# GpSimd waits at every second tile for the landing of the results ahead

**Trace summary.** How to read it: one execution, slowest core, us unless ns; L and a number is a source line. 1 busy time by engine, 2 the same in 40 slices (tenths; PEclk the granted TensorE clock), 3 DMA queues, 4 the chain that set the end, 5 groups by cost and what they waited for, 6 DMA issues and landing times.

```text
span 1055.6 us, 22521 instructions
## 1 busy us (share of the span) xinstructions
PE 851.1 (81%) x6345; PEld 741.6 (70%) x6345; DVE 643.9 (61%) x1309; ACT 500.0 (47%) x1215; POOL 666.2 (63%) x593
## 2 busy tenths in 40 slices
PE   4348996899798999989998578998958958874983
PEld 3347995897587877877787355887857848863973
DVE  4876354423597988998899987887942502310332
ACT  4436653483445546464555055645234524431441
POOL 3576777678687883465686465456756565755562
PEclk9999998999899999999999679999986979996997
DMA  8415333832254211541121321423222225732773
GB/s 287 129 50 114 81 76 92 190 77 72 57 133 112 51 43 37 121 105 35 38 61 26 105 62 31 88 59 66 52 56 63 62 75 107 176 92 59 191 191 132
DMA packets 170488, 96.44 MB, mean 91 GB/s; under 512 B 137712, under 2 KB 154406, under 8 KB 169604
## 3 DMA queue, kind: packets, MB, share of 16 engines
q1 hardware_dynamic: 152420, 59.29, 24.3%
q0 software_dynamic: 17952, 35.71, 11.4%
HBM read 25.77 MB, written 52.35 MB: 74 GB/s over the span
## 4 chain that ended last, share of the span: by engine, by line
PE 22%; DVE 12%; issue 11%; DMA 11%; SPq 9%; POOL 9%; ACT 2%; POOLq 0%; ACTq 0%; DVEq 0%
PE bank L977 7%; POOL x_sorted L586 6%; DMA x_sorted<-hl,slots_all 5%; PE bank L960 5%; SPq L469 4%; POOL y_pairs L603 2%; PE bank L848 2%; DVE prod L1165 2%; PE bank L875 2%; DMA y_in<-y_pairs 2%; PE bank L862 2%; DMA xsT<-x_sorted 2%; SPq L473 2%; DVE prod L1176 2%; SPq L466 1%
## 5 line engine op out<-in xcount | busy, mean ns | idle before, releaser
L603 POOL DMA_INDIRECT y_pairs<-y_sb,tile_ids x305 | 359.0, 1177 | 213.7 <-issue 133.6
L764 ACT ACTIVATE h_f<-bank,b_cols 128x256 f32<-128x256 f32 (+1 forms) x736 | 263.8, 437 | 295.8 <-PE bank L960 293.3
L586 POOL DMA_INDIRECT x_sorted<-hl,slots_all x256 | 298.6, 1166 | 161.0 <-issue 81.8
L977 PE MATMUL bank<-w_sb,h_f 128*128 x2440 | 323.0, 284 | 1.7 <-ACT h_f L764 1.6
L977 PEld LDWEIGHTS bank<-w_sb,h_f 128*128 128x128 f32 x2440 | 297.8, 197 | 7.9 <-issue 3.1
L960 PE MATMUL bank<-xsT,w_hl 128*128 128x256 f16 (+1 forms) x2208 | 255.5, 266 | 56.4 <-DMA xsT<-x_sorted 51.5
L960 PEld LDWEIGHTS bank<-xsT,w_hl 128*128 x2208 | 197.7, 102 | 91.4 <-issue 64.7
L1430 DVE TENSOR_TENSOR y_sb<-bank,tile_ids 128x256 f32<-128x256 f32 (+1 forms) x184 | 68.7, 374 | 217.2 <-PE bank L977 215.9
L1211 DVE TENSOR_TENSOR prod<-score,qkv 128x2304 f32<-128x2304 f32 x32 | 81.6, 2551 | 0.2
L1165 DVE TENSOR_TENSOR prod<-qkv 128x2304 f32<-128x2304 f32 x32 | 81.4, 2551 | 0.2
L971 PE MATMUL bank<-b_hl,ones_b 128*128 x184 | 48.4, 263 | 37.9 <-DVE y_sb L1430 37.4
(11 more groups left out here) (159 smaller groups left out, 853.3 us busy)
## 6 DMA issues: line engine op xcount, KB each, us to landing
y_in<-y_pairs SPq DMA_DIRECT2D x28, 512.0 KB
x_sorted<-no_rows SPq DMA_DIRECT2D x7, 720.0 KB, 4.5
y_pairs<-y_sb,tile_ids POOLq DMA_INDIRECT x305
x_sorted<-hl,slots_all POOLq DMA_INDIRECT x256
x_sorted<-no_rows SPq DMA_DIRECT2D x56, 72.0 KB, 1.6
x_sb<-in_L_attn_x SPq DMA_DIRECT2D x3, 1024.0 KB, 6.3
out<-x_sb SPq DMA_DIRECT2D x3, 1024.0 KB
xsT<-x_sorted SPq DMA_TRANSPOSE x184
```

The costliest lines, as they stand in the source:

```text
L586: pool.indirect_dma_start(out=x_sorted[p], out_offset=bass.IndirectOffsetOnAxis(ap=slots_all[:, at:at + 1], axis=0), in_=hl[:, c % 2, i // ...
L603: pool.indirect_dma_start(out=y_pairs, out_offset=bass.IndirectOffsetOnAxis(ap=tile_ids[:, t.n % IDS, i, 0:1].bitcast(U32), axis=0), in_=y ...
L764: ins = act.activation(h_part(t, b)[:, k, :], bank[h_banks.uses[u][0]][:, k * t.slots:(k + 1) * t.slots], ACT.Gelu, bias=b1_cols[:, bass.d ...
L977: ins = pe.matmul(into[:, half, :], h_part(t, c // t.per)[:, c % t.per, half * P:(half + 1) * P], w2_flat[:, bass.ds((e * HC + c) * D, D)] ...
```

**Starting point.**

| | before |
|---|---|
| time, median of 3 runs (lowest to highest) | 1057.84 us (1055.01 to 1062.6) |
| profiled execution: its own time, its span | 1057.4 us, 1055.6 us |
| TensorE busy | 851.1 us (81%) |
| VectorE busy | 643.9 us (61%) |
| GpSimd busy | 666.2 us (63%) |
| ScalarE busy | 500.0 us (47%) |
| scatters to y_pairs (L603) | 305, 359.0 us busy, 1177 ns mean |
| scatters to x_sorted (L586) | 256, 298.6 us busy, 1166 ns mean |
| mean granted clock of TensorE | 0.924 |

**Computes.**

```python
def _L0_ffn_ref(x, Wg, bg, W1, b1, W2, b2):
    xt = x.reshape(-1, 128)
    scores = jax.nn.softmax(xt @ Wg + bg, axis=-1)
    topk_probs, topk_idx = jax.lax.top_k(scores, 2)
    h = jax.nn.gelu(jnp.einsum('nd,edh->enh', xt, W1) + b1[:, None, :], approximate=False)
    eo = jnp.einsum('enh,ehd->end', h, W2) + b2[:, None, :]
    sel = jnp.take_along_axis(jnp.transpose(eo, (1, 0, 2)), topk_idx[:, :, None], axis=1)
    return jnp.einsum('nk,nkd->nd', topk_probs, sel)      # reshaped to x

x = x + 0.5 * ffn(layernorm(x))
x = x + attention(layernorm(x))     # 16 heads, window of 9 positions back
x = x + 0.5 * ffn(layernorm(x))
```

**Patch.** Ahead of the scatter of tiles 2, 4, 6 and so on, GpSimd waits until every scatter of the tile just ahead (t.n - 1) has landed. y_moves(place, n) is the count that the semaphore of that place has when all tiles below n are done.

```diff
                 for t in ALL_TILES:
                     pool.wait_ge(ids_loaded[t.n % IDS], (t.n // IDS + 1) * DMA)
                     pool.wait_ge(y_ready, t.n + 1)
+                    if t.n and t.n % 2 == 0:
+                        pool.wait_ge(y_scattered[(t.n - 1) % IDS], y_moves((t.n - 1) % IDS, t.n))
                     carry_waits(pool)
                     for i in range(t.halves):
                         pool.indirect_dma_start(
```

**Predicted.** GpSimd's one fixed order of scatters was taken to hold back later results and the next part's x_sorted rows. 29 exposed waits, 55 us, less about 17 us taken back, gave +38 us: 1096 us, between 1068 and 1135.

**Outcome.** Run time went up by 9.1%.

| | before | with the change |
|---|---|---|
| time, median of 10 runs (lowest to highest) | 1058.12 us (1053.52 to 1062.91) | 1154.63 us (1149.9 to 1159.19) |
| profiled execution: its own time, its span | 1057.4 us, 1055.6 us | 1154.21 us, 1152.4 us |

The ratio is 1.0911, with a 95% interval of 1.0881 to 1.0941: 96 us slower, and outside the predicted range of 1068 to 1135 us. Ratios here leave out executions that the chip ran in a slower state, so a ratio can differ a little from that of the medians beside it.

A forecast was written before the change was run, and what follows sets the result against it.

The forecast's parts named there:

- The price of a wait: Where GpSimd runs back to back, each added wait costs about 1.9 us; 91 would be 173 us if all were exposed.
- Four stretches named as exposed: Exposed waits: 9 around 150 to 200 us, 6 at 843 to 861, 8 at 886 to 935, 6 in the last part; 55 us.
- "Most are not" exposed: Most of the 91 added waits cost nothing, hidden by GpSimd's slack beside TensorE's wide tiles and by the result buffers.
- a slack of 1.2 us a pair: At wide tiles, GpSimd needs 5.2 us of TensorE's 6.4 us a pair; with the wait 7.1 us, a deficit of 0.7.
- the ring of eight result buffers: Across the kernel, the eight result buffers hide the deficit for a while; with TensorE's pace they take back about 17 us.
- The strongest way to the other side: Fewer scatters in flight let xsT loads (chain waits 3.00 and 7.17 us) land sooner: about 1045 us; faster by over 1% 0.07.

**Why the prediction had the side right and the size wrong.**

The main cause of the 96 us: GpSimd issues every scatter of the kernel in one fixed order, and at 71 of the 91 new waits it stands still until its own last scatter has landed, for 151.9 us in all. Only about a third of this is won back later, and its last tile starts 97.5 us later than before. With 90 such waits aimed three tiles back the kernel took 1055.82 us (ratio to before 1.0017). With no landing awaited, but GpSimd kept busy for 1.84 us ahead of 75 of the same tiles, it took 1157.27 us, against 1154.63 us with the change. The gaps ahead of the even tiles, which are those with the new wait, then grew by 147.3 us where the change adds 142.8, and the last tile started 99.4 us late instead of 97.5. So neither the waits as instructions nor the drained queue cost anything that shows: lost time of GpSimd is enough for the whole loss.

Step by step. The slip of a tile is by how much later its first scatter starts with the change than without it; times are those of the kernel before.

- **The price of a wait, about 1.9 us (2.20 against 0.30 us of gap).** Right in the common case, with gaps of 2.16, 2.25 and 2.21 us, and near in the mean, 2.1 us at the 71. It missed the long ones: a landing of 4.13 us at 165.06, and in the last part gaps of 4.65, 4.95 and 6.88 us. The Trainium skill, "DMA: Bandwidth & Descriptors", section "Anatomy of one DMA — SWDGE (gpsimd) path", gives a DMA issued by GpSimd a fixed cost of about 2.0 us plus bytes over 436 GB/s; for one scatter of 64 KB that makes an estimate of 2.15 us. The trace comes near it for most of them, with a median of 2.4 us to landing and a least of 2.1, and disagrees for its longest, 6.9 us.
- **Four stretches named as exposed, with 29 waits and 55 us.** 26 waits there had a price, of 65.0 us together. At 150 to 200 us it was 5 waits and 11.6 us (9 waits forecast, 17 us), at 843 to 861 us 5 waits and 8.5 us (6 and 11), at 886 to 935 us 6 waits and 13.6 us (8 and 15), and in the last part 10 waits and 31.2 us (6 and 11). The first three were sized too high and the last much too low, by the long landings just named and by four more waits; that their sum comes near is partly luck.
- **"Most are not" exposed.** This is the step that failed. Outside these stretches the forecast had nothing; 45 waits had a price there, 86.9 us together, 32 of them between 200 and 760 us. From tile 24 to tile 112 (about 188 to 760 us) the slip grew by 36.8 us. With the change at tiles 44 to 112 alone the kernel lost 20 to 30 us. The forecast's ground was a slack of 1.2 us a pair, TensorE's 6.4 us less four scatters of 1.29 us, read where TensorE has its wide tiles at 137.88 and 141.09 us. GpSimd had no slack at that very place:

```profile
137.36 0.98 POOL L603 DMA_INDIRECT y_pairs<-y_sb,tile_ids  x1 [0.30 <-issue]
...
139.93 0.98 POOL L603 DMA_INDIRECT y_pairs<-y_sb,tile_ids  x1 [0.30 <-issue]
...
142.63 0.98 POOL L603 DMA_INDIRECT y_pairs<-y_sb,tile_ids  x1 [0.30 <-issue]
```

  These are the first scatters of tiles 8, 9 and 10 in the kernel before. The result of tile 8 was made at 131.46 us, 5.9 us before its scatter: GpSimd was behind and ran back to back, and each wait from tile 6 to tile 14 cost the full 1.8 to 2.1 us. The budget for a pair also left out the 256 scatters of rows that share GpSimd's order with the 305 of results. Of the 75 even tiles that directly follow another tile in this order, 54 have a gap of no more than 0.32 us ahead of them in the kernel before. The profile had the sign of it in the attention too: a scatter of results takes 1177 ns in the mean where the plain one takes 0.98 us, and 30 of the 35 that took over 1.5 us lie between 280 and 760 us.
- **17 us taken back by "the ring of eight result buffers" and TensorE's pace.** The size and the cause were wrong. About 54 us were taken back, in GpSimd's own time: 27.5 us in the gaps ahead of odd tiles, 17.4 us in other gaps, 9.5 us in shorter scatters. The ring doesn't show as the cause: with 12 places instead of 8 the changed kernel took 1167.0 us (ratio to before 1.096, 1.086 to 1.106), and with 16 places for the ids 1151.0 us (1049.61 us with these places and no wait), so neither recovers anything worth the name. Where GpSimd did have slack, the arithmetic held: between tiles 28 and 32, with gaps of 0.41 to 2.17 us before, the slip grew by 0.9 us a pair, where the forecast had a deficit of 0.7.
- **The strongest way to the other side, fewer scatters in flight and so quicker loads of xsT.** It did not show: TensorE waited 90.6 us for xsT instead of 51.5.

The sum: 65.0 + 86.9 - 54.4 = 97.5 us of slip, against 55 - 17 = 38 us forecast. The waits held to be free make up more than the 59 us missed; 10 us more come from the named stretches, and 37 us more than forecast were taken back.

What stays open: by how much each way passes GpSimd's lateness on (rows of the next part behind results, the loads of y_pairs at the end of a part, VectorE's wait for a buffer) was not taken apart. The chain that ended last shows the first, with TensorE's wait at the start of the second part going from 5.97 to 13.78 us. The counts above come from one trace of each kernel. TensorE's mean granted clock also fell, from 0.924 to 0.892, and its busy time rose from 851.1 to 872.0 us with the same instructions; with GpSimd kept busy instead it was 0.896 and 872.7 us. So the lower clock comes with GpSimd's lost time whether or not landings are awaited. What share it has of the 96 us the runs don't tell.

**What to carry to other kernels.**

Where an engine issues DMAs in a fixed order, look for waits for its newest one: here 91 of them cost 9%, and 90 aimed three tiles back cost nothing that shows. To judge what a stall costs, look at the gaps between the instructions of the stalled engine in every stretch, and at how long each takes there: a run of gaps of the least size (0.30 us here) means that the engine has no slack there, whatever its busy share and whatever the pace of the engine that feeds it. Don't count a ring of buffers as giving time back to a late engine unless that engine later has idle time to catch up in; here a longer ring gave back nothing.

**What the runs showed of the hardware.**

- **Starting again after a wait has a price of its own.** The scatter issued at 152.25 us had landed 2.21 us later, at 154.46; the next began at 155.40, 0.94 us after it. With GpSimd filling a byte row in place of the wait for a landing, the gap from the end of the fill to the next scatter was 0.88 us, and between scatters with nothing to wait for it is 0.30 us. So 0.94 - 0.30 = 0.64 us, about a third of a wait's price of 1.9 us, is this restart and not the transfer.
- **A landing can be several times as long as the median:** 6.9 us against 2.4. The longest, on the chain of the kernel after, and what SyncE issued beside it (start, length, what):

```profile
1102.73 6.92 DMA y_pairs<-y_sb,tile_ids
```

```profile
1103.04 0.41 SPq L525 DMA_DIRECT2D out<-x_sb  x1
```

  A store of 1024 KB went out 0.31 us after the scatter. That the store made it long is a guess from this one meeting and was not tested.
- **Some scatters of results take GpSimd longer in the stretch in which VectorE works on the attention:** in the kernel before, 30 of the 114 scatters at 280 to 760 us took over 1.5 us (up to 3.11) and 1 of the 116 after it, against a least of 0.98. That VectorE's work is the cause was not tested.
